# Reordering the middle stage of a graph/attention/expert layer: when gathers, attention weights, half of the mix and the x loads are issued

**Trace summary.** The page is one execution under the profiler, slowest core; times in us unless marked ns, Lnnn a source line. Parts: engine busy times, 40 slices in busy tenths (PEclk is TensorE's granted clock), DMA queues, the critical chain, the costliest instruction groups (busy, mean ns, idle before and its releaser), DMA issues. The chain is left out here.

```text
span 1509.4 us, 30436 instructions
## 1 busy us (share of the span) xinstructions
PE 1422.9 (94%) x9008; PEld 1277.1 (85%) x9008; DVE 1131.7 (75%) x2907; ACT 896.8 (59%) x2017; POOL 686.0 (45%) x604
## 2 busy tenths in 40 slices
PE   5999999998999999999399999999999999999995
PEld 4999999997887887787299999999999999999994
DVE  5888888884588888889457768668686786777764
ACT  2555554453366666666366767667676766757662
POOL 1210011112678778776414554554545644555533
PEclk8999999998699999989599999999999999999998
DMA  4433333332255444456211211313213231212000
GB/s 86 89 75 87 75 85 88 80 83 66 69 127 128 123 122 116 121 128 165 70 58 35 78 20 30 83 42 97 47 39 82 50 92 40 73 43 50 7 16 19
DMA packets 131135, 112.46 MB, mean 75 GB/s; under 512 B 69069, under 2 KB 116878, under 8 KB 130937
## 3 DMA queue, kind: packets, MB, share of 16 engines
q1 hardware_dynamic: 78196, 72.83, 19.1%
q0 software_dynamic: 52864, 38.82, 11.6%
HBM read 76.17 MB, written 43.85 MB: 80 GB/s over the span
## 5 line engine op out<-in xcount | busy, mean ns | idle before, releaser
L1422 POOL DMA_INDIRECT out<-q_all,to_i x128 | 179.0, 1398 | 326.2 <-issue 291.4
L1624 DVE TENSOR_TENSOR h_lo<-q_all,h_hi 128x496 fp32r<-128x496 f32 x256 | 173.4, 677 | 197.9 <-PE psY L1685 82.4
L1500 ACT ACTIVATE h_hi<-psH,b_sb 128x496 fp32r<-128x496 f32 x256 | 172.4, 673 | 230.0 <-PE psH L1708 213.3
L1685 PE MATMUL psY<-w_hi,h_hi 128*124 128x256 f32 x1024 | 289.2, 282 | 0.0
L1685 PE MATMUL psY<-w_hi,h_lo 128*124 128x256 f32 x1024 | 287.1, 280 | 0.0
L1685 PE MATMUL psY<-w_lo,h_hi 128*124 128x256 f32 x1024 | 286.8, 280 | 0.0
L1685 PEld LDWEIGHTS psY<-w_lo,h_hi 128*124 128x124 f32 x1024 | 188.9, 184 | 9.0
L1685 PEld LDWEIGHTS psY<-w_hi,h_hi 128*124 128x124 f32 x1024 | 188.8, 184 | 8.0
L1685 PEld LDWEIGHTS psY<-w_hi,h_lo 128*124 128x124 f32 x1024 | 189.1, 185 | 0.0
L1409 POOL DMA_INDIRECT q_all<-out,from_i x112 | 163.8, 1462 | 54.6 <-issue 54.6
L1502 ACT ACTIVATE q_all<-psH,b_sb 128x496 f32<-128x496 f32 x256 | 170.6, 666 | 0.0
(11 more groups left out here) (241 smaller groups left out, 3307.8 us busy)
## 6 DMA issues: line engine op xcount, KB each, us to landing
x_sb<-in_x SPq DMA_DIRECT2D x50, 448.0 KB
q_all<-in_L_ffn_w SPq DMA_DIRECT2D x16, 1024.0 KB, 7.5
graph_table<-tab_sb SPq DMA_DIRECT2D x25, 511.0 KB
out<-xd SPq DMA_DIRECT2D x25, 448.0 KB
x_sb<-in_x SPq DMA_DIRECT2D x50, 52.0 KB
out<-q_all,to_i POOLq DMA_INDIRECT x128, 4.3
q_all<-out,from_i POOLq DMA_INDIRECT x112, 4.4
graph_table<-tab_sb SPq DMA_DIRECT2D x25, 59.3 KB
```

The costliest lines, as they stand in the source:

```text
L1422: pool.indirect_dma_start(out=out, in_=o_sb[:, par, j, :], in_offset=None, out_offset=bass.IndirectOffsetOnAxis(ap=to_i[:, par, j:j + 1], ...
L1500: act.activation(h_hi[:, f % 4, :], psH[f % 2][:, 0:TS3], ACT.Relu, bias=b1_sb[:, bass.ds(e * NF + f, 1)]).then_inc(s_hhi_ready, 1)
L1624: nc.vector.tensor_tensor(h_lo[:, f % 4, :], hf[:, f % 4, :], h_hi[:, f % 4, :].bitcast(F32), ALU.subtract).then_inc(s_hlo_ready, 1)
L1685: ins = nc.tensor.matmul(psY[par][j // 2][0:T3, (j % 2) * D:(j % 2 + 1) * D], hh[:, f % 4, j * T3:(j + 1) * T3], w[:, f, :], start=f == 0 ...
```

**Timings so far.**

| what | before |
|---|---|
| median of three runs | 1506.59 us |
| the profiled execution, its own time | 1511.12 us |
| its span in the trace | 1509.4 us |
| granted TensorE clock, mean of the span | 0.95 |
| busy over the span: PE, DVE, ACT, POOL | 94%, 75%, 59%, 45% |
| first and last `xd` write (50 in 25 steps) | 387.8 and 718.3 us |
| 540 to 560 us: PE, DVE, ACT, POOL busy of 20 us | 19.81, 17.34, 13.71, 14.08 |
| the same stretch: granted clock | 0.91 |
| 400 to 420 us: PE, DVE busy of 20 us, granted clock | 19.55, 12.39, 0.69 |
| two `xd` writes one step apart | 559.92 and 572.52 us |

**Task.**

```python
xn = _layernorm(x)                                        # x: 12500 x 256
x = x + gnn(xn, edge_index, ...) + mix(xn[None], ...)[0]  # the two branches below
x = x + ffn(_layernorm(x)[None], ...)[0]                  # 8 experts, one per token

# gnn: 4 heads of 64
xt = (xn @ weight).reshape(-1, heads, out_ch)
alpha = softmax(leaky_relu(alpha_l[row] + alpha_r[col], 0.01), axis=1)
tmp = einsum('nh,nhd->nd', alpha[:n], xt[col[:n]])        # broadcast to all heads
# mix: linear attention, q = elu(q)+1
attn = einsum('bhnd,bhde->bhne', q, context) * D_inv
out = attn @ Wproj.T + bproj
# ffn routing
logits = h @ gate_w + gate_b; idx = argmax(softmax(logits))
pos = (cumsum(one_hot, axis=0) * one_hot).sum(-1) - 1     # place of a token in its expert
```

**Patch.** Four things are changed in the middle stage. The `gl` gathers of a step wait for the first attention operation of that step, which is the one that reads `gl`; the `gx` gathers wait for the product as before. On TensorE half of `mix(s + 1)` (kc = 0) is issued ahead of `positions(s)`, the other half behind. On VectorE the three operations on the attention weights of step s + 1 are issued ahead of `place(s)`, the product behind it as before. The load of x for step s + 3 is issued once `x_part(s + 1)` has read its buffer, where the load for step s + 2 was issued once `mix(s)` was done.

```diff
                 def step(s, par, h, ahead):                    # SyncE
                     sp.wait_ge(s_x2_ready, 2 * (s + 1))
                     split_dma(sp, tok(out, s, D), xd[:, par, :, :], T, x_out[par])
+                    if ahead > 2:
+                        sp.wait_ge(s_x_mm, s + 2)
+                        load(s + 3, 1 - par)
                     if ahead > 1:
-                        sp.wait_ge(s_mix_mm, 2 * (s + 1))
-                        load(s + 2, par)
...
                 def step(s, par, h, ahead):                    # GpSimd
                     if ahead > 1:
-                        pool.wait_ge(s_pr, NPR * s + 1)
+                        pool.wait_ge(s_att, NATT * s + 1)
                         pool.wait_ge(idx_in[par], 16 * (h + 1))
                         passed(pool, s_pool_passed)
-                        gather(par, idx[:, par, :, :])
+                        gather(par, idx[:, par, :, :], 0)
+                        pool.wait_ge(s_pr, NPR * s + 1)
+                        passed(pool, s_pool_passed)
+                        gather(par, idx[:, par, :, :], 1)
...
                     if ahead > 0:                              # VectorE, in its step
                         att_scores(s + 1, 1 - par, h + par + 1)
                     if first:
                         q_scaled(1)
+                    if ahead > 0:
+                        att_weights(s + 1)
                     place(s)
                     if ahead > 0:
-                        att_sum(s + 1, 1 - par)
+                        att_product(s + 1, 1 - par)
...
-                        nc.tensor.matmul(psM[0:T, j, 0:MW], ident_x[:, :], x_sb[:, par, j, :], start=True, stop=False)
-
-                def mix(s):
-
-                    for kc in range(KC):
+                        ins = nc.tensor.matmul(psM[0:T, j, 0:MW], ident_x[:, :], x_sb[:, par, j, :], start=True, stop=False)
+                    ins.then_inc(s_x_mm, 1)
+
+                def mix(s, parts):
+
+                    for kc in parts:
...
                         listed(s - 1, range(J - 1, J), False)  # TensorE, in its step
+                    if ahead > 0:
+                        mix(s + 1, range(1))
                     positions(s, ahead)
                     if ahead > 0:
-                        mix(s + 1)
+                        mix(s + 1, range(1, KC))
                     if ahead > 1:
                         den_spread(s + 2)
```

More of the change, by code:

```diff
@@ L730, in gps_layer @@
             s_place = sem_in(ph, "s_place")
+            s_x_mm = sem_in(ph, "s_x_mm")
             s_away = sem_in(ph, "s_away")
@@ L779, in _ @@
                 sp.dma_start(idx[:, 0, :, :], idx_all[:, 2, :, :]).then_inc(idx_in[0], 16)
+                sp.wait_ge(s_x_mm, 1)
+                load(2, 0)
                 def step(s, par, h, ahead):
@@ L798, in _, with gather @@
             def _(pool):
[L799 to L804, removed]
+                def gather(par, at, n):
+                    to, of = ((gl, table_l), (gx, table))[n]
+                    for j in range(J):
+                        pool.indirect_dma_start(out=to[:, par, j, :], out_offset=None, in_=of,
+                                                in_offset=bass.IndirectOffsetOnAxis(ap=at[:, n, j:j + 1], axis=0))\
+                            .then_inc(gat[par], 16)
                 for s in range(2):
-                    gather(s, idx_all[:, s, :, :])
+                    for n in range(2):
+                        gather(s, idx_all[:, s, :, :], n)
                 def step(s, par, h, ahead):
                     if ahead > 1:
-                        pool.wait_ge(s_pr, NPR * s + 1)
+                        pool.wait_ge(s_att, NATT * s + 1)
                         pool.wait_ge(idx_in[par], 16 * (h + 1))
                         passed(pool, s_pool_passed)
-                        gather(par, idx[:, par, :, :])
+                        gather(par, idx[:, par, :, :], 0)
+                        pool.wait_ge(s_pr, NPR * s + 1)
+                        passed(pool, s_pool_passed)
+                        gather(par, idx[:, par, :, :], 1)
                 over_steps(pool, step)
@@ L977, in att_scores, with att_weights @@
                       .then_inc(s_att, 1)
-                def att_sum(s, par):
+                def att_weights(s):
                     dve.wait_ge(s_att_exp, s + 1)
@@ L987, in att_sum, with att_product @@
                       .then_inc(s_att, 1)
+                def att_product(s, par):
                     dve.wait_ge(s_att, NATT * s + 7)
@@ L1104, in _ @@
                 att_scores(0, 0, 1)
-                att_sum(0, 0)
+                att_weights(0)
+                att_product(0, 0)
                 over_steps(dve, step)
@@ L1251, in _ @@
                 x_part(0, 0, 1)
-                mix(0)
+                mix(0, range(KC))
                 q_ksum(1, 1)
```

**Forecast.** The prediction took VectorE to set the middle stage's steps, with TensorE nearly as full. About half of 17 us over 24 steps was added: 1506.6 + 7.9 = 1514.5 us, range 1501 to 1524 us.

**Outcome.** Change in run time: +2.7%.

The changed kernel takes 1548.29 us (median of 8 runs, 1547.10 to 1550.17; one more execution took 1542.78); the kernel before takes 1507.98 us on the same chip (8 runs). The ratio is 1.0266, with a 95% interval of 1.0252 to 1.0280: 40 us slower. The profiled execution took 1547.90 us, with a span of 1546.2 us against 1509.4 us.

The account below looks back on a forecast made before the run.

Parts of the forecast that it names:

- The direction, and the rate at the full clock: Middle stage: half of the mix (1.9 us) outlasts TensorE's gap (0.55 us), so the product starts 0.7 us later per step.
- The step that failed: Middle stage: of 17 us over 24 steps about half counts, 7.9 us, since TensorE-set lower-clock steps lose nothing.
- The other moves: Middle stage: earlier gl gathers and x loads bring nothing, since no VectorE wait for gathers shows.
- The strongest way to the other side: TensorE sets more middle-stage steps; filling 0.5 us per step gives 1495 us; chance of faster by over 0.2%: 0.20.

**Why the prediction was wrong.**

**The main cause.** 1514.5 us was predicted, and 1548.29 us measured. Half of TensorE's mix ahead of the positions costs the time. With the mix put back whole behind them, and all else as changed, the kernel took 1510.55 us against 1510.72 us for the kernel before (ratio 1.0009); with that one move made in the kernel before, it took 1557.92 us (1.0318). The path is: the positions come late, VectorE waits for them (15.4 us in 13 waits between 440 and 640 us, before 3.8 us in ten), so product, weighted rows and `xd` are late, and TensorE's next `x_part` waits for the accumulator (21.2 us in 14 waits, before 3.2 us in eight). In the whole stage TensorE's time without a matmul grew by 25.8 us, and it was busy 11.2 us longer.

**The direction, and the rate at the full clock, held.** The prediction said that half of the mix (1.9 us) is longer than TensorE's wait for `oh_sum`, and that the product would start 0.7 us later in its step. Measured at the full clock: 9.30 us behind `lg` instead of 8.72, so 0.6 us. A full-clock step takes 13.1 to 13.6 us; before, it took 12.6 to 13.0, and 13.5 to 13.7 where it followed a step with a low stretch.

**The step that failed.** The prediction then took about half of 24 times 0.7 us, 7.9 us in sum, because steps at a lower clock "are set by TensorE and lose nothing", and the filled gap before the positions even gains some there. They lose the most. In the changed kernel a step whose mean granted clock was 0.88 or 0.89 takes 14.8 to 15.1 us, and one at 0.79 takes 16.0 to 16.4 us; in the kernel before, the steps at 0.87 took 13.2 to 13.7 us, and the one at 0.77 took 14.31. With the half of the mix moved and nothing else, steps at 0.89 took 15.1 to 15.7 us. That TensorE is busy all the time in such a step was read rightly (13.44 of 13.54 us in one at 0.87); that VectorE sets the steps was taken from one step at the full clock. What was missed is that most of these steps have no gap to fill, and where the delay goes. Of the 21 steps between the first and the last ones of the kernel before, 13 have a low stretch. In ten of them, and in three right behind one, TensorE's earlier work ended 0.2 to 0.6 us behind `oh_sum`, as in this one (500.38 against 499.99):

```profile
499.78 0.21 DVE L1049 TENSOR_REDUCE oh_sum<-oh 125x8 bf16<-125x32 bf16 x1
499.79 0.59 PE L1224 MATMUL psP<-at_block,at_row 125*124 125x256 f32 x2
```

All that is put there makes the positions late. In the kernel before, the low stretch from 487.4 to 490.8 us fell on the mix, which grew from 3.80 to 5.47 us and ran until 492.93. VectorE was placing and forming the product beside it until 492.39, and its first `xd` write started at 492.43: it did not wait. Once half of the mix stands ahead of the positions, VectorE has to wait for that half, and TensorE's work from `x_part` to the positions is one chain with VectorE's, so a low stretch there is paid nearly in full: `x_part` and `listed` took 3.03 us longer in one step (3.88 and 2.65 us instead of 2.04 and 1.46), and its product started 2.88 us later.

**How the 37 us divide.** In 21 steps between the first and the last ones, the mean step went from 13.32 us (413.24 to 692.90) to 14.72 us (414.99 to 724.07), 29.4 us in all. The full-clock delay of 0.58 us would be 12.2 us of it; the other 17 us are thus put down to the low stretches, which is a difference and not a measurement of its own. Part of it is that there was more low time: 68.5 us at the clock of 0.50 in these 21 steps, before 47.8. At half the rate the 20.7 us more are at most about 10 us of TensorE's time (an estimate). It is not only the amount: with a single matmul ahead, the low time was that of before (47.8 us), and the 21 steps still took 287.75 us against 279.66. The first step took 2.2 us more, the last 1.0, and the one before the last 4.5 us, 3.9 of them in the meeting told below.

**A smaller test of the same error.** With a single matmul of the mix ahead of the positions, 0.24 us, I still expected it to fit into the gap and cost at most 4 us. The kernel took 1517.56 us against 1510.72. The full-clock step stayed at 12.59 us, but steps with a low stretch went to 14.30 and 13.90 us: in one of them TensorE's earlier work ended at 572.27 us, behind `oh_sum` at 571.34. The gap before the positions is there only in the steps without a delay, which was to be seen in the kernel before: TensorE waited for `oh_sum` in 8 of those 21 steps, for 5.7 us in all.

**The other moves.** The prediction said that the earlier gathers and x loads bring nothing, since VectorE never waited for a gather. With these and the earlier weights in place and the mix whole, the time was that of before (1510.55 against 1510.72 us). The run moves the three together, so that single small effects of opposite sign would not show. The weights ahead of the placing are not idle in the changed kernel: the half of the mix without the other moves took 1557.92 us, ratio 1.0318, and the whole change has the ratio 1.0266. They fill part of the wait that the late positions open; which share the gathers and loads have in that was not run.

**The strongest way to the other side.** The prediction also weighed that TensorE sets more of the steps than it took, so that filling a gap of 0.5 us in each would bring 1495 us. The first half is so: in 13 of 21 steps TensorE came behind `oh_sum`. But just there it had no gap to fill. No kernel with matmuls ahead of the positions was faster than before; with one it was 7 us slower.

**What to carry to other kernels.**

An idle gap of one engine can be filled only by work shorter than the gap in every step, also in those where the clock or an earlier delay has closed it; what goes in front of a result that another in-order engine waits for must be counted against that engine. When two engines are both nearly full, look for the work that runs beside the other engine's chain: here the mix ran beside placing and product, and this was also what absorbed the low-clock stretches. A delay should be priced in each kind of step that the trace shows, at the low clock too, before it is multiplied.

**What the runs showed of the hardware that was not expected.**

**Where the low clock falls.** In the steady steps of the kernel before and with the mix put back, the stretches at 0.50 fall on the mix, 8 to 9 us behind the `xd` write (from 487.4 us, with `xd` at 478.89). In the changed kernel they fall at the start of the step, on `x_part` and `listed` (with a single matmul ahead too, from 565.5 us with `xd` at 563.60), once in three steps about 6.8 us long instead of 3.4. In the changed kernel the long one told above began at 575.7, within the 1.57 us in which TensorE waited for `lg` (up to 576.43); before, the one at 487.4 began as the positions ended and the mix started. Low time in all was larger: 182.0 us of the span instead of 151.6 (mean clock 0.94 and 0.95), all of the difference in the middle stage (102.4 instead of 71.7 us). With the mix put back it was 137.4 us. Why the stretches moved, joined and grew is left open.

**A memset against a small VectorE operation.** Near the end of the stage, in the changed kernel (GpSimd's row, then VectorE's):

```profile
734.47 3.53 POOL L826 MEMSET q_all<- 124x4096 f32 x1
```

```profile
734.00 4.03 DVE L1072 TENSOR_SCALAR block_f<-slotf 125x4 f32<-125x4 f32 x1
734.08 3.95 DVE L1075 TENSOR_REDUCE lsum<-lex 125x4 f32<-125x32 f32 x1
```

The operation on 125 x 4 values usually takes 0.17 us, and ends here at 738.03, with the memset at 738.00. In the kernel before, the same memset (705.11, 3.54 us) met the `xd` writes and the statistics, which took their usual 1.29 and 1.39 us. The other kernels bear this out: with all eight matmuls ahead, the memset (789.19, 3.53 us) met the same small operation, which took 3.65 us; in the other three experiments it met the `xd` writes and the statistics, at their usual length. So it costs about 3.5 to 3.9 us or nothing, by what it meets. The Trainium skill, "SBUF — State Buffer", section "SBUF: two separate sides", says that VectorE and GpSimd share a pair of ports under an exclusive lock, which some VectorE operations need and others do not; the meetings agree with that, though no run here takes the lock apart from the rest. Which of the two came first is not settled: the small operation is recorded as starting 0.47 us ahead of the memset, during the last gather.

**A short pause behind the mix.** The first weight load of the positions, directly behind mix matmuls, shows 0.35 us of idle time with nothing that it waited for, in all 13 steps from 440 to 640 us of the changed kernel (4.5 us in all). The matmuls show no gap there: the first one of the positions starts at 570.39 in the step shown above, and the mix is counted until 570.46. So no run here shows that the pause costs time.
